# Shorter warming, weights on another queue, and loads moved behind a gather, in a mixture-of-experts, attention, mixture-of-experts kernel

## The chip, the core and the metric

The kernel runs on one core of a Trainium2 chip. The metric is device time in microseconds. TensorE (PE) multiplies matrices, VectorE (DVE), ScalarE (ACT) and GpSimd (POOL) work elementwise, SyncE (SP) issues DMA transfers. ScalarE and GpSimd issue transfers too; each issuer has a queue, and all queues share 16 DMA engines. Engines run their own instruction streams in order and meet at semaphores.

## What is computed

x is (8, 512, 128) in float32: 4096 tokens of 128 features. Three residual layers follow one another:

```python
x = x + 0.5 * ffn(layernorm(x), Wg, w1, w2)
x = x + attention(layernorm(x), wq, wk, wv, biases)      # 16 heads of 8 features, rotary positions, softmax
x = x + 0.5 * ffn(layernorm(x), Wg, w1, w2)

def ffn(x, Wg, w1, w2):                 # 16 experts, 512 hidden features, 256 places for each expert
    gate = softmax(xr @ Wg);  idx = argmax(gate, axis=1)
    loc = place of the token among the tokens of its expert, in order;  valid = loc < 256
    h = relu(dispatched @ w1[e]);  expert_out = h @ w2[e]
    return expert_out[idx, loc] * gate[idx] * valid
```

## The kernel before

**Opening.** SyncE loads x in four groups of eight tiles of 128 tokens (`load_x`, two transfers a group) and then w1 of the first four experts (`load_w1`). TensorE runs small matmuls that nothing reads (`warm_array`), averages the gate matrix, and then for each group transposes its tiles (`turn_group`), computes gate logits (`group_logits`) and counts the tokens ahead of each token in its expert (`count_group`). ScalarE copies transposed tiles out of PSUM (`keep_group`) and, behind each copy, issues a quarter of all w2 (`load_w2`). VectorE centres the gate matrix (`centre_gate`), measures group 0 for the layernorm (`measure_piece`), chooses experts (`choose_group`) and computes places (`place_group`); ScalarE and VectorE mark the places, and TensorE adds each group to a table of which token stands in which place (`add_to_table`). VectorE reads the table (`read_table`, line 612), and GpSimd gathers the rows of the first four experts. Groups go in pairs: choose 0, choose 1, place 0, place 1, then 2 and 3. `keep_array_busy` issues matmuls on constants that nothing reads, so many as its second argument says; here they are called fillers.

**First expert loop** (`pe_experts`, `dve_experts`, `pool_first_experts`). For expert n: GpSimd gathers its 256 token rows (two indirect transfers, line 798), VectorE measures and centres them (lines 830 to 850), TensorE transposes them (line 907), multiplies by w1 (line 927) and w2 (line 947), ScalarE applies the relu, VectorE scales the result (line 859), SyncE writes it to DRAM (`write_y`). Rows are gathered four experts ahead in a ring, and GpSimd issues the gather of n + 4 after the deviation of n + 2. SyncE's order in turn n of the loop is: w1 of n + 4, then the result of n, then whatever the turn carries: four of the twenty `attention_constants` in each of the turns 2 to 6 (query and key weights, value weights, value bias, eight bias pieces, eight rope pieces of 64 KB), x of batches 0, 1, 2 in the turns 4, 6, 8 (`load_x1`), and the constant rows of all three row buffers in turn 9 (`write_units`).

**Opening of the attention.** GpSimd gathers the experts' results of batch 0 (`gather_first_y`, in halves), VectorE adds and normalises, TensorE transposes and projects, VectorE rotates. Queries (c = 0) and keys (c = 1) are each split into two fp16 parts and written to DRAM rows, three slots for each side: part 0 in two slots, part 1 in one (`write_parts`, `PART_SLOTS`). SyncE writes the queries, ScalarE the keys. Each then loads its half of quad 0 (four heads) back (`load_side`). The maxima of the first two quads follow: TensorE computes a pair of score blocks (`max_pair`, line 1594), VectorE takes the maxima (line 1607). GpSimd splits the maxima of a quad into fp16 parts (`split_shift`, line 1614), which go into the score product. Batch 1 is prepared meanwhile: `prep_turn`, four `project` and `project_v`, placed by hand between the maxima.

**Batches.** Eight batches of four quads follow, then routing and the second expert loop. There, too, `load_w1` waits for `w1_used`, which the first product with w2 of expert n - 4 increments.

Of the kernel before, what the change touches and what calls it, by code (L numbers as in the profile page):

```python
# [27 lines left out]
EXPERTS, HID = 16, 512  # L28
# [71 lines left out]
def macaron_block_kernel(nc, x, wq_t, wk_t, wv_t, qk_bias, v_bias, wg, w1, w2, rope, identity, count_mats,  # L100
# [3 lines left out]
    with ExitStack() as ctx:  # L104
# [125 lines left out]
        w1_used = sem("w1_used")  # L230
# [555 lines left out]
        def load_w1(sp, n):  # L786
            k = n % UNROLL
            if n >= UNROLL:
                sp.wait_ge(w1_used, n - UNROLL + 1)
            sp.dma_start(w1_ring[:, k, :], w1[n % EXPERTS]).then_inc(w1_loaded[k], 16)  # L790
# [144 lines left out]
        def expert_out(pe, n, turn_next):  # L935

            e, k = n % EXPERTS, n % UNROLL
            if n < EXPERTS and n % UNROLL == 0:
                pe.wait_ge(w2_loaded[n // UNROLL], 16)
            pe.wait_ge(hidden_ready, 2 * n + 2)  # L940
            if n >= 2:
                pe.wait_ge(y_used, n - 1)
            for s in range(ST):
                for c in range(FC):
                    if turn_next and (s, c) == (ST - 1, 0):
                        turn_slots(pe, n + 2, (k + 2) % UNROLL)
                    i = nc.tensor.matmul(out_place(n, s), hidden[:, k % 2, c, s * P:(s + 1) * P],  # L947
                                         w2_sb[:, e, c, :], start=c == 0, stop=c == FC - 1)
                    if s == 0 and c == 0:
                        i.then_inc(w1_used, 1)  # L950
                if n >= FINELY or s == ST - 1:
                    i.then_inc(y_placed, 1)
# [557 lines left out]

        def write_part(eng, n, c, part):

            eng.wait_ge((first_part_ready, parts_ready)[part], n * 2 + (c + 1))
            if n >= ROW_BUFFERS:
                for g in range(QUADS):
                    eng.wait_ge(quad_loaded[g], loads_of((n - ROW_BUFFERS) * QUADS + g))
            first, last, step = PART_SLOTS[c][part]
            for slot in range(first, last + 1, step):
                eng.dma_start(qk_rows[n % ROW_BUFFERS, :, :, slot, :, c, :].rearrange("g h d t -> (g h) d t"),
                              parts[:, c, part, :]).then_inc(parts_written[c], 16)  # L1520
# [504 lines left out]
        def _(sp):  # L2025
            for g in range(GROUPS):
                load_x(sp, g)
            for n in range(UNROLL):
                load_w1(sp, n)
            for n in range(EXPERTS):  # L2030
# [3 lines left out]
                if 2 <= n < 7:  # L2034
                    for dst, src in attention_constants[4 * (n - 2):4 * (n - 1)]:
                        sp.dma_start(dst, src).then_inc(weights_loaded, 16)
                if n in (4, 6, 8):
                    load_x1(sp, n // 2 - 2)
                if n == 9:
                    write_units(sp)  # L2040

            sp.wait_ge(ring_cleared, 2)
            write_parts(sp, 0, 0)
            load_side(sp, 0, 0)
# [68 lines left out]
        def _(dve):  # L2113
# [9 lines left out]
            i.then_inc(ring_cleared, 1)  # L2123
            dve.wait_ge(gate_loaded, 16 * len(gate_constants))
            centre_gate(dve)
            for piece in range(3):
                measure_piece(dve, 0, piece)
# [60 lines left out]
        def _(act):  # L2188
# [4 lines left out]
            for g in range(GROUPS):  # L2193
                keep_group(act, g)
                load_w2(act, g)
# [11 lines left out]
            write_parts(act, 0, 1)  # L2207
# [13 lines left out]
        def _(pe):  # L2221
            pe.wait_ge(averaging_and_carry_set, 1)
            warm_array(pe, 20)
            pe.wait_ge(gate_loaded, 16 * len(gate_constants))
            average_gate(pe)
            warm_array(pe, 4)
# [12 lines left out]
            keep_array_busy(pe, 14, 0)  # L2239
            add_to_table(pe, 0)  # L2240
            count_group(pe, 2)
# [18 lines left out]
            keep_array_busy(pe, 102, 0)  # L2260
# [3 lines left out]
            prep_turn(pe, 1)  # L2264
            for q in range(2):
                for j in range(UNITS):
                    max_pair(pe, q, j)
                    if (q, j) in ((0, 2), (0, 3), (0, 4), (0, 5)):
                        project(pe, 1, j - 2)
                    if (q, j) == (0, 6):  # L2270
# [76 lines left out]
```

## Time and profile before

| | us |
|---|---|
| median of 3 runs | 595.88 (594.49 to 598.13) |
| the profiled execution | 595.71 |
| its span in the trace | 593.9 |
| TensorE / VectorE busy in the span | 543.1 / 436.1 |
| ScalarE / GpSimd busy in the span | 367.4 / 367.5 |

The times below are from the start of the span. In a timeline, an entry is a run of like instructions: start, sum of busy time, engine, line, operation, output and inputs, count, and in brackets the idle time of the engine before it and what ended that. An engine's name with a q is its sequencer, which issues transfers. Matmuls overlap, so a busy TensorE is not at its peak. In float32 a matmul is two passes, each an instruction. The granted clock is a share of 2.4 GHz: 1.00 is 2.4, 0.50 is 1.2.

### The profile page before, as it was taken

Reading aid. Unit: us, or ns where it says so; the run is one execution under the profiler, and the core shown is the slowest. Engines: PE = TensorE matmul, PEld = TensorE weight load, DVE = VectorE, ACT = ScalarE, POOL = GpSimd, SP = SyncE. Lnnn points to the kernel's source line nnn. Section 1 sums busy time; section 2 is a strip of 40 time slices with the busy share of each in tenths; the row PEclk is TensorE's granted clock in tenths of the full one; section 3 lists DMA queues with packets and bytes.
Section 4 is the critical chain, followed back from the end, with each engine's and each line's share of the span. In section 5 each row is a group of like instructions: output and inputs, shape, how many; then the busy total and the mean of one; then the engine's idle time right before and its main releaser. Section 6 shows DMA issues by size and latency. Waiting matters only on the chain.

```text
span 593.9 us, 13325 instructions
## 1 busy us (share of the span) xinstructions
PE 543.1 (91%) x5046; PEld 299.8 (50%) x5046; DVE 436.1 (73%) x941; ACT 367.4 (62%) x524; POOL 367.5 (62%) x576
## 2 busy tenths in 40 slices
PE   9889979999989999999999999999999999999995
PEld 8769878965322323332322332322323232789995
DVE  4844545386988888988988988988999991236663
ACT  2623333112378788888888888888888889134442
POOL 1166768838765685787788788666642604227775
PEclk9889999999899999999999999999999999999998
DMA  9814554122225042042042142131231200125541
GB/s 266 243 36 112 168 183 143 46 80 81 63 87 193 20 131 63 24 133 79 28 131 72 36 132 73 52 100 66 55 100 49 55 20 23 35 65 139 146 128 33
DMA packets 50754, 54.77 MB, mean 92 GB/s; under 512 B 7462, under 2 KB 35903, under 8 KB 50690
## 3 DMA queue, kind: packets, MB, share of 16 engines
q1 hardware_dynamic: 41932, 38.45, 22.3%
q0 software_dynamic: 4096, 8.18, 4.8%
q10 hardware_dynamic: 4662, 7.29, 4.1%
q8 instruction: 40, 0.66, 0.5%
q14 instruction: 24, 0.20, 0.1%
HBM read 32.84 MB, written 18.15 MB: 86 GB/s over the span
## 4 chain that ended last, share of the span: by engine, by line
PE 51%; ACT 16%; POOL 6%; issue 6%; DVE 3%; DMA 0%; POOLq 0%; ACTq 0%; DVEq 0%
ACT probs L1670 15%; PE psum L1684 13%; PE psum L1661 7%; PE psum L1594 6%; PE psum L947 6%; PE psum L927 5%; PE psum L371 4%; DVE neg_max L1607 3%; PE psum L1446 3%; POOL prep_xn L1404 2%; POOL prep_y L1195 1%; PE psum L1462 1%; PE psum L1699 1%; POOL prep_rstd L1396 1%; PE psum L907 1%
## 5 line engine op out<-in xcount | busy, mean ns | idle before, releaser
L1607 DVE TENSOR_REDUCE neg_max<-psum 128x2 f32<-128x1024 f32 x256 | 303.4, 1220 | 34.9 <-PE psum L1594 31.6
L1670 ACT ACTIVATE probs<-psum 128x1024 f32<-128x1024 f32 x256 | 256.8, 1022 | 58.7 <-PE psum L1661 56.1
L1684 PE MATMUL psum<-probs,v_ring 128*32 128x256 f32 x2048 | 164.5, 392 | 5.3 <-issue 3.3
L1594 PE MATMUL psum<-qk_ring 24*128 24x512 f16 x512 | 99.0, 386 | 17.7 <-ACT probs L1670 13.5
L1661 PE MATMUL psum<-qk_ring 26*128 26x512 f16 x512 | 99.8, 386 | 1.3 <-DVE neg_max L1607 0.6
L1661 PEld LDWEIGHTS psum<-qk_ring 26*128 26x128 f16 x512 | 24.1, 91 | 107.8 <-issue 68.9
L1684 PEld LDWEIGHTS psum<-probs,v_ring 128*32 128x32 f32 x2048 | 41.7, 108 | 57.8 <-issue 47.1
L947 PE MATMUL psum<-w_sb,hidden 128*128 128x128 f32 x512 | 66.8, 275 | 0.0
L947 PEld LDWEIGHTS psum<-w_sb,hidden 128*128 128x128 f32 x512 | 64.4, 192 | 1.7
L927 PE MATMUL psum<-slot_xn_t,w_ring 128*128 128x256 f32 x256 | 63.5, 392 | 0.9 <-ACT slot_xn_t L956 0.9
L371 PE MATMUL psum<-counters 128*128 128x256 bf16 x491 | 58.1, 275 | 0.0
L960 ACT ACTIVATE hidden<-psum 128x512 f32<-128x512 f32 x64 | 36.3, 589 | 30.4 <-PE psum L927 30.4
L1594 PEld LDWEIGHTS psum<-qk_ring 24*128 24x128 f16 x512 | 24.6, 91 | 54.4 <-ACT probs L1670 35.7
L927 PEld LDWEIGHTS psum<-slot_xn_t,w_ring 128*128 128x128 f32 x256 | 47.8, 197 | 7.2 <-ACT slot_xn_t L956 1.7
L371 PEld LDWEIGHTS psum<-counters 128*128 128x128 bf16 x491 | 47.1, 99 | 7.9 <-issue 2.5
L775 POOL DMA_INDIRECT slots<-stage,dest x32 | 32.2, 1007 | 17.4 <-DVE dest L684 9.3
L972 POOL DMA_INDIRECT out<-new_rows x32 | 32.2, 1006 | 17.3 <-issue 13.6
L798 POOL DMA_INDIRECT slot_rows<-x,token_of x32 | 33.2, 1038 | 12.7 <-issue 8.1
L956 ACT COPY slot_xn_t<-psum 128x256 f32<-128x256 f32 x32 | 11.9, 373 | 43.7 <-PE psum L907 43.6
L1195 POOL DMA_INDIRECT prep_y<-y_rows,y_row_of x32 | 33.6, 1050 | 8.6 <-issue 7.6
L1480 POOL TENSOR_TENSOR proj<-proj,rope_sb 128x512 f32<-128x512 f32 x28 | 35.2, 1281 | 2.5 <-DMA proj<-proj 1.4
L842 POOL TENSOR_TENSOR slot_rstd<-slot_spread,minus_half 128x2 f32<-128x2 f32 x32 | 23.2, 728 | 18.5 <-DVE slot_spread L850 18.1
(196 smaller groups left out, 583.7 us busy)
## 6 DMA issues: line engine op xcount, KB each, us to landing
w_ring<-w SPq DMA_DIRECT2D x32, 256.0 KB, 2.9
qk_ring<-qk_rows SPq DMA_DIRECT2D x31, 256.0 KB, 2.6
qk_rows<-parts SPq DMA_DIRECT2D x45, 128.0 KB
proj<-proj SPq DMA_DIRECT2D x24, 128.0 KB, 2.1
slots<-stage ACTq DMA_DIRECT2D x4, 584.0 KB, 3.0
slot_rows<-slots SPq DMA_DIRECT2D x16, 146.0 KB, 2.3
probs<-x SPq DMA_DIRECT2D x8, 256.0 KB, 5.4
y_rows<-new_rows SPq DMA_DIRECT2D x16, 128.0 KB, 2.4
```

Of the source, the lines that this page charges most:

```text
L371: nc.tensor.matmul(psum[:, bank, 0:2 * P], counters[:, 0, :], counters[:, :, :].rearrange("p a b -> p (a b)"), start=True, stop=True)
L798: pool.indirect_dma_start(out=slot_rows[:, k, s, 0:D], out_offset=None, in_=x[:, :], in_offset=bass.IndirectOffsetOnAxis(ap=token_of[:, s, ...
L927: i = nc.tensor.matmul(psum[:, 2 + 2 * (k % 2) + c // 2, (c % 2) * CAP:(c % 2 + 1) * CAP], w1_ring[:, k, c * P:(c + 1) * P], slot_xn_t[:, ...
L947: i = nc.tensor.matmul(out_place(n, s), hidden[:, k % 2, c, s * P:(s + 1) * P], w2_sb[:, e, c, :], start=c == 0, stop=c == FC - 1)
L960: nc.scalar.activation(hidden[:, k % 2, c:c + 2, :], psum[:, 2 + 2 * (k % 2) + c // 2, :].rearrange("p (c n) -> p c n", c=2), ACT.Relu).th ...
L1195: pool.indirect_dma_start(out=prep_y[:, n % 2, t, :], out_offset=None, in_=y_rows[:, :], in_offset=bass.IndirectOffsetOnAxis(ap=y_row_of[: ...
L1480: unit.tensor_tensor(proj[:, 2 * c + side, :], proj[:, 2 * c + side, :], rope_sb[:, c, side, :], ALU.mult).then_inc(rope_step, 1)
L1594: i = nc.tensor.matmul(psum[:, ring_bank(("max", q, j)) + pair, :], qk_ring[rows, g, 0, tile * P:(tile + 1) * P], qk_ring[rows, g, 1, :], ...
L1607: nc.vector.tensor_reduce(neg_max[:, q % 2, 2 * par:2 * par + 2, tile], psum[:, bank:bank + 2, :], AX.X, ALU.max, negate=True).then_inc(ma ...
L1661: i = nc.tensor.matmul(psum[:, ring_bank(("scores", q, j)) + pair, :], qk_ring[rows, g, 1, tile * P:(tile + 1) * P], qk_ring[rows, g, 0, : ...
L1670: nc.scalar.activation(probs[:, tile, par::2, :], psum[:, bank:bank + 2, :], ACT.Exp, scale=SCALE).then_inc(scores_used, 1)
L1684: i = nc.tensor.matmul(psum[32 * head:32 * head + 32, BENCH["weighed", pair], columns], v_ring[:, q % QUADS, tile, head, :], probs[:, tile ...
```

## The change

- `warm_array` runs 11 matmuls instead of 20 ahead of the gate average, and the four behind it go.
- `load_w2` moves from ScalarE, between its copies, to SyncE, behind x and the first four w1.
- `load_w1` waits for `hidden_placed` (the product of expert n - 4 with w1 is complete) instead of `w1_used`, which goes.
- VectorE measures the first half of group 0 ahead of the wait for the gate matrix.
- TensorE counts group 2 ahead of adding group 0 to the table.
- The attention constants go three at a time in the turns 0 to 6. x of batch 0 is loaded in turn 8. x of batch 1, the constant rows and x of batch 2 are issued behind the loop, when the second half of the first gather of results has landed.
- SyncE writes one of the three slots of the keys.
- 73 fillers instead of 102 stand ahead of the first maxima; the transposes of batch 1 move behind the third pair of maxima, its projections one pair later.

```diff
 def load_w1(sp, n):
-                sp.wait_ge(w1_used, n - UNROLL + 1)
+                sp.wait_ge(hidden_placed, 2 * (n - UNROLL + 1))
 def expert_out(pe, n, turn_next):
-                    if s == 0 and c == 0:
-                        i.then_inc(w1_used, 1)
+        def write_slot(eng, n, c, part, slot):
+            eng.wait_ge((first_part_ready, parts_ready)[part], n * 2 + (c + 1))
+            eng.dma_start(qk_rows[n % ROW_BUFFERS, :, :, slot, :, c, :].rearrange("g h d t -> (g h) d t"),
+                          parts[:, c, part, :]).then_inc(parts_written[c], 16)
 # SyncE
+            for c in range(EXPERTS // UNROLL):
+                load_w2(sp, c)
             for n in range(EXPERTS):
                 if n + UNROLL < EXPERTS:
                     load_w1(sp, n + UNROLL)
                 write_y(sp, n)
-                if 2 <= n < 7:
-                    for dst, src in attention_constants[4 * (n - 2):4 * (n - 1)]:
+                if n < 7:
+                    for dst, src in attention_constants[3 * n:3 * (n + 1)]:
                         sp.dma_start(dst, src).then_inc(weights_loaded, 16)
-                if n in (4, 6, 8):
-                    load_x1(sp, n // 2 - 2)
-                if n == 9:
-                    write_units(sp)
+                if n == 8:
+                    load_x1(sp, 0)
+            sp.wait_ge(half_gathered[1], 16 * 2)
+            load_x1(sp, 1)
+            write_units(sp)
+            load_x1(sp, 2)
             sp.wait_ge(ring_cleared, 2)
             write_parts(sp, 0, 0)
+            write_slot(sp, 0, 1, 0, 2)
             load_side(sp, 0, 0)
 # VectorE
+            measure_piece(dve, 0, 0)
             dve.wait_ge(gate_loaded, 16 * len(gate_constants))
             centre_gate(dve)
-            for piece in range(3):
-                measure_piece(dve, 0, piece)
+            measure_piece(dve, 0, 1)
+            measure_piece(dve, 0, 2)
 # ScalarE
                 keep_group(act, g)
-                load_w2(act, g)
...
-            write_parts(act, 0, 1)
+            write_slot(act, 0, 1, 0, 0)
+            write_slot(act, 0, 1, 1, 1)
             load_side(act, 0, 1)
 # TensorE
-            warm_array(pe, 20)
+            warm_array(pe, 11)
             pe.wait_ge(gate_loaded, 16 * len(gate_constants))
             average_gate(pe)
-            warm_array(pe, 4)
...
             keep_array_busy(pe, 14, 0)
+            count_group(pe, 2)
             add_to_table(pe, 0)
-            count_group(pe, 2)
             keep_array_busy(pe, 6, 0)
...
-            keep_array_busy(pe, 102, 0)
+            keep_array_busy(pe, 73, 0)
...
-            prep_turn(pe, 1)
             for q in range(2):
                 for j in range(UNITS):
                     max_pair(pe, q, j)
-                    if (q, j) in ((0, 2), (0, 3), (0, 4), (0, 5)):
-                        project(pe, 1, j - 2)
-                    if (q, j) == (0, 6):
+                    if (q, j) == (0, 2):
+                        prep_turn(pe, 1)
+                    if (q, j) in ((0, 3), (0, 4), (0, 5), (0, 6)):
+                        project(pe, 1, j - 3)
+                    if (q, j) == (0, 7):
                         project_v(pe, 1)
```

## Rows read from the trace of the kernel before

**Rows 1.** Timeline of TensorE in the first 15 us.

```profile
1.04 7.14 PE L377 MATMUL psum<-averaging 128*128 128x128 f32 x40 [1.04 <-DVE carry L2115]
...
9.13 1.91 PE L432 MATMUL psum<-ident,probs 128*128 128x128 f32 x16
...
11.36 3.75 PE L450 MATMUL psum<-wg_centred,probs 128*128 128x64 f32 x32 [0.32 <-ACT probs L441]
```

**Rows 2.** Stretches, line 377 alone: stretch, length, busy (passes), granted clock, DMA, GB/s.

```profile
1.00:5.88 4.88, 4.84 (x22) 4.84 (x23) 1.00 0.81 219
...
6.30:8.00 1.70, 1.70 (x17) 1.69 (x16) 1.00 1.17 288
```

**Rows 3.** Line 2004, the two x transfers of group 1, issued at 1.8 and 2.3.

```profile
DMA to landing us min/median/max: 4.6/4.8/5.1
```

**Rows 4.** DMA issues: queue, count, KB, us to landing; issued at 1.22.

```profile
wg_sb<-wg ACTq DMA_DIRECT2D x1, 8.0 KB, 3.8
```

**Rows 5.** Timeline from 17 to 32: ScalarE, VectorE, and ScalarE's queue.

```profile
17.59 4.54 ACTq L2009 DMA_DIRECT2D w_sb<-w  x1
...
22.26 1.30 ACT L527 ACTIVATE probs<-place_iota,all_loc 128x256 bf16<-128x256 bf16 x3 [3.81 <-issue]
...
25.70 0.29 DVE L502 TENSOR_TENSOR group_place<-psum,carry 128x128 f32<-128x128 f32 x1 [1.59 <-PE psum L492]
...
31.52 0.19 DVE L612 COPY token_tile<-psum 128x32 f32<-128x32 f32 x1 [1.08 <-PE psum L601]
```

**Rows 6.** Stretches: length, busy of PE, PEld, DVE, ACT, POOL, granted clock, DMA.

```profile
36.00:38.00 2.00, 0.51 (x5) 0.21 (x3) 0.93 (x5) 0.00 (x0) 1.70 (x2) 1.00 0.25 66
...
40.00:41.00 1.00, 0.37 (x2) 0.00 (x0) 0.93 (x6) 0.59 (x1) 0.69 (x2) 0.62 0.24 66
...
47.00:48.00 1.00, 1.00 (x11) 1.00 (x10) 0.00 (x0) 0.48 (x1) 0.90 (x1) 0.96 0.29 74
...
80.00:82.00 2.00, 0.00 (x0) 0.00 (x0) 1.24 (x8) 0.00 (x0) 0.00 (x0) 1.00 0.49 157
```

**Rows 7.** Waits from 48 to 110: us in total, times, longest.

```profile
PE psum L907 <- DVE slot_xn L847: 4.7, 5, 2.7
```

**Rows 8.** Timeline from 73 to 81: SyncE's queue and VectorE.

```profile
73.25 2.59 SPq L2036 DMA_DIRECT2D rope_sb<-rope  x4
...
78.67 1.82 SPq L790 DMA_DIRECT2D w_ring<-w  x1
...
80.69 0.49 DVE L830 BATCH_NORM_STATS2 slot_stats<-slot_rows 128x6 f32<-128x128 f32 x2 [3.48 <-DMA slot_rows<-x,token_of]
```

**Rows 9.** Line 1190, x of batches 0 to 2, in the expert loop.

```profile
DMA to landing us min/median/max: 2.7/4.5/9.9
```

**Rows 10.** Timeline from 119 to 131: VectorE and SyncE's queue.

```profile
119.18 0.61 DVE L1244 SCALAR_TENSOR_TENSOR x_rows<-prep_y,weight_of,x_rows 128x128 f32<-128x128 f32 x2 [0.87 <-DMA prep_y<-y_rows,y_row_of]
...
127.49 1.84 SPq L1519 DMA_DIRECT2D qk_rows<-parts  x3
...
130.61 1.13 DVE L1232 SCALAR_TENSOR_TENSOR x_rows<-prep_y,weight_of,x_rows 128x128 f32<-128x128 f32 x4
```

**Rows 11.** Timeline from 127 to 150: the first maxima and what is ahead.

```profile
127.67 11.30 PE L371 MATMUL psum<-counters 128*128 128x256 bf16 x102
...
130.06 1.91 ACTq L1519 DMA_DIRECT2D qk_rows<-parts  x3
...
136.01 0.36 ACTq L1550 DMA_DIRECT2D qk_ring<-qk_rows  x1
...
139.77 21.59 DVE L1607 TENSOR_REDUCE neg_max<-psum 128x2 f32<-128x1024 f32 x19 [4.03 <-PE psum L1594]
...
149.00 0.20 POOL L1614 TENSOR_SCALAR shift_whole<-neg_max 128x16 f32<-128x16 f32 x1 [1.10 <-DVE neg_max L1607]
```

**Rows 12.** Waits of SyncE's queue: us in total, times, longest.

```profile
SPq L1562 <- DMA qk_ring<-qk_rows: 2.1, 1, 2.1
```

**Rows 13.** Page, part 2: GB/s in 40 equal slices of the span.

```profile
GB/s 266 243 36 112 168 183 143 46 80 81 63 87 193 20 131 63 24 133 79 28 131 72 36 132 73 52 100 66 55 100 49 55 20 23 35 65 139 146 128 33
```

More of the change, by code:

```diff
@@ L229, in macaron_block_kernel @@
         w1_loaded = [sem(f"w1_loaded{k}") for k in range(UNROLL)]
-        w1_used = sem("w1_used")
         slots_loaded = [sem(f"slots_loaded{k}") for k in range(UNROLL)]
```

## The prediction

> **What bounds the kernel now.** I read the chain of waits first: it runs through the opening (routing, up to the first gather), the first expert loop, the opening of the attention, eight attention batches and the second expert loop, one after another, so what a stage saves ahead of the batches reaches the end. The batches and the second loop are hardly touched. Then the timeline and the stretches of each of the first three stages.
>
> In the opening TensorE warms up before it does anything: 40 passes from 1.04, the first transposes at 9.13, the first gate logits at 11.36 [rows 1]. The passes change pace: 22 by 5.88, then 17 in 1.7 us [rows 2]. The inputs were there sooner: the gate matrix by 5.0 (1.22 + 3.8) [rows 4], x of group 1 by 7.4 (2.3 + 5.1) [rows 3]. Later, ScalarE spends 4.54 us issuing the last piece of the second weights and starts its marks at 22.26; table group 0 waits for the marks, the counts of group 2 stand behind it on TensorE, and VectorE idles 1.59 for them before 25.70 [rows 5].
>
> In the expert loop TensorE waited five times for VectorE's centred rows, 4.7 us in all and 2.7 at the worst [rows 7]; the gathered rows that VectorE centres came late. Before that, TensorE stands still between the filling matmuls and the first rows (0.51 busy in 36 to 38); its grant falls within 40 to 41 (mean 0.62) to the 1.2 GHz level and is back at the other shortly after 47 [rows 6].
>
> At the opening of the attention, TensorE fills from 127.67 for 11.30, and VectorE's nineteen maxima run without a gap from 139.77 [rows 11], so their start is what counts. SyncE waited 2.1 us for the key half, which ScalarE issued at 136.01 [rows 11, 12]: quad 0 was complete at 138.1.
>
> **Shorter warming.** Eleven warming matmuls are 22 passes, so they end at 5.88 [rows 2], near the change of pace, and the four behind the gate average go. The average then runs at about 6.0, group 0 turns from 6.1 to 7.1 (half of the 1.91 in [rows 1]), group 1 from 7.4, when it lands, to 8.4. Logits start at 8.4 instead of 11.36: 2.95 us. VectorE now measures group 0's first half ahead of the gate; that falls in its wait for TensorE's average and costs nothing; without that cover it would stand behind the average as before, and still ahead of the logits.
>
> **Second weights on SyncE.** Four issues leave ScalarE. On SyncE they stand behind x and the first four w1, and ahead of w1 of expert 4, which is not wanted until expert 0 has used its own, after the gather that follows 31.52. If that cover went, the 4.54 of [rows 5] would be the price. ScalarE's marks of group 0 now start when VectorE has the places. With the counts of group 2 put ahead of the table as well, the 1.59 in front of 25.70 goes. Behind it VectorE's places, ScalarE's last marks and the table read at 31.52 [rows 5] keep their spacing. Opening: 2.95 + 1.59 = 4.5. Bounds: 1.6, if the warming gains nothing, and 4.5; I take 4.5, since each input has a landing time.
>
> The 46 fillers and the gap behind them stay as long as they were, so I leave the half-clock stretch where it is relative to the gather. It lasts about 6.8 us and costs somewhat under half of that, 3; bounds of this item 0 and 3 less.
>
> **w1 released by the hidden layer.** The wait passes one expert earlier on SyncE; TensorE never waited for w1 in [rows 7], so the value is only that w1 is out of the way of the gathers. Taken as 0; the increment removed from TensorE is 0.
>
> **Loads leave the expert loop.** The worst stall is readable: four rope pieces issued from 73.25, x of batch 1 behind them, w1 whose issue alone took 1.82 at 78.67, and rows that VectorE got only at 80.69 after 3.48 of waiting [rows 8]. The x load in this backlog took 9.9 to land, another 2.7 [rows 9]. The change takes from the loop x of batches 1 and 2 and the three constant rows (5 x 256 KB) and x of batch 0 from its place among the constants, and deals the twenty constants three a turn instead of four, from turn 0. Gain: 0 to 4.7. The heavy stall needs rope and x together; but rope's 512 KB stays, spread over three turns, and x of batch 0 now sits where x of batch 2 sat. I leave 1.0 of the 4.7 and take 3.7.
>
> The Trainium skill (DMA: Bandwidth & Descriptors, Why a DMA increments its semaphore by 16 and not by 1) says that a DMA runs on as many engines, up to 16, as divide the slowest dimension of both its sides. A rope piece is read as (2, 8, 1024), so by the rule two engines carry all of it. The 9.9 agrees with such a backlog. By the rule three pieces a turn still keep these two engines full and late gathers go on: that is the second rival below.
>
> **Loads behind the opening gather.** SyncE now waits for the second half of y of batch 0 (VectorE uses it at 119.18), then issues five transfers ahead of the query rows at 127.49 [rows 10]. The quickest x load landed after 2.7 [rows 9], of which its 256 KB at 266 GB/s [rows 13] are 1.0; so the five flow from about 121 and, being 1.28 MB, for 4.9, until 126. The y gathers of batch 1 run meanwhile; their rows are wanted at 130.61 [rows 10]. So there is cover of about 1.5 us ahead of the query rows and more for the gather. Price 0; if the cover goes, 1 to 2 us on the maxima.
>
> **Opening maxima.** Quad 0 was complete at 138.1, but TensorE filled to 139.0 (127.67 + 11.30) and turned batch 1 before its first maximum; VectorE began at 139.77. With 73 fillers (29 fewer, at 0.11 each 3.2 us) and the turn moved behind the third pair, maxima begin about 0.4 after the quad: 1.2 us. One key write goes from ScalarE to SyncE, so the last of ScalarE's three issues of 1.91 / 3 starts 0.6 sooner, and so does the load: 1.8 together. Bounds: below 1.1, for GpSimd's split of quad 0 at 149.00 had waited only 1.10 for the maxima [rows 11] and then holds the quads behind; above 3.7, where the 73 fillers end at 135.7 and the first maximum runs at 136.1. I take 1.8, nearer to the row that limits it: GpSimd's work for batch 1 ahead of that split moves up with TensorE too, if less. Batch 1's projections come one maximum later relative to the maxima; they feed GpSimd alone, ahead of the same split, and are in that bound.
>
> **Sum.** 4.5 + 3.7 + 1.8 = 10.0. The profiled execution took 595.7 (span 593.9, and 1.8 around it), the median is 595.9. 595.7 - 10.0 = 585.7; I say **585.5**. With 4.7 from the loop and 3.7 from the maxima it is 582.8, with 1.8 and 1.1 it is 588.3: its own range.
>
> **Rivals.**
>
> *The half-clock stretch does not come back.* Everything moves by 4.5 us, and TensorE's standstill of 80 to 82 left the grant at 1.00 [rows 6]. Then 3 less: 582.5. Against it: the gap itself is the same. The Trainium skill (TensorE: Matmul & The Clock Gate, Part 1) says that the monitor runs freely and isn't reset by the kernel's start, so an equal gap need not fall alike; no row here shows that.
>
> *The rope pieces go on blocking.* Spread over three turns, they keep the late engines busy all the same. If only 1 of the 4.7 comes back: 595.7 - 4.5 - 1.0 - 1.8 = 588.4.
>
> *The clock rises late.* With 22 passes and then pauses while x lands, TensorE may stay at 1.2 GHz. The first two groups' transposes and logits (1.91 + 3.75 [rows 1]) would take twice as long, 5.7 more, of which 0.9 hides in the wait for group 1: 4.8, so 590.3; if groups 2 and 3 pay too, 595.1. It cancels the opening's gain once both groups of the first pair are slow. Against it: the pace changed about 6, where the warming now ends.
>
> *Spreading multiplies the collisions (slower).* Seven turns carry constants instead of five. If each delayed its gather like the worst wait, 2.7, the loop would pay 18.9 instead of 4.7: 595.7 - 4.5 - 1.8 + 14.2 = 603.6. It decides from 1.6 us a turn ((4.7 + 6.3) / 7). Against it: the small bias pieces and single weights move little.
>
> **How the numbers follow.** Forecast 0.42, no half clock 0.24, rope blocks 0.20, late clock 0.07, collisions 0.04, other mishaps in the moved loads 0.03 (587 to 592). The range goes below from the half-clock rival with the full 4.7 and 3.7 (579.8), and 1.8 further, half of what the three runs before lie apart, to 578; above to the lower late clock, 590.5. It leaves out some 1.3 in 10. One per cent, 6 us, is about what a measurement of this kernel tells from no change; faster by more means below 589.9: 0.42 + 0.24 + 0.18 = 0.84. Within 1%: 0.12. Slower: 0.04.
>
> **What would show it.** First logits at 8.4, no idle in front of the placing of group 2, and the table read at 27.0; waits of VectorE for gathered rows of at most 1 to 2 us in all, and no x load of 9.9; the first maximum at 129.8 (139.77 less 1.8 and the 8.2 of the earlier stages), with no gap in the maxima. It is wrong if transposes run at the slow pace after the warming, if the stalls move to turns 4 to 8 instead of going, or if the query rows land later behind the moved loads.

## The result and the profile after

The changed kernel took **585.62 us** (584.65 to 586.62) against 595.64 for the kernel before on the same chip: a ratio of 0.9831 with a 95% interval of 0.9802 to 0.9859, so 8.4 to 11.8 us less. The prediction said 585.5. The profiled execution took 585.26 with a span of 583.4, against 595.71 and 593.9. The number was right. The terms behind it were right in part, and their errors cancelled, which is luck. Both spans cut at the same events, one profiled execution of each:

| stage (us) | before | after | difference | forecast |
|---|---|---|---|---|
| start to table read | 31.52 | 26.77 | -4.75 | -4.5 |
| to the first centred rows | 6.29 | 6.31 | 0.0 | 0 |
| to the first subtraction of the expert loop | 11.32 | 9.77 | -1.55 | 0 |
| to the sixteenth subtraction | 59.58 | 57.26 | -2.32 | -3.7 |
| to the first maximum | 31.06 | 28.54 | -2.52 | -1.8 |
| to the first maximum of batch 7 | 308.50 | 309.07 | +0.57 | 0 |
| to the end | 145.6 | 145.7 | +0.1 | 0 |

"Subtraction" is the name that the expectations use for VectorE's last step on an expert's rows (`new_rows`); it is in fact the scaling of the expert's result, a multiplication. There is one every 3.73 us when nothing waits; this is called the beat. The sixteen, before and after (start of the first and of the last at the end of the times):

```profile
L859 DVE TENSOR_TENSOR new_rows<-psum,slot_rstd x16: 424/425/426, 49.1 to 108.7; 128x256 f32<-128x256 f32 x16
```

```profile
L858 DVE TENSOR_TENSOR new_rows<-psum,slot_rstd x16: 424/425/426, 42.8 to 100.1; 128x256 f32<-128x256 f32 x16
```

The opening of the kernel after, timeline of TensorE and VectorE (start, length, engine, line, operation; idle time before in brackets):

```profile
1.04 4.66 PE L376 MATMUL psum<-averaging 128*128 128x128 f32 x22 [1.04 <-DVE carry L2123]
...
7.25 1.09 PE L431 MATMUL psum<-ident,probs 128*128 128x128 f32 x8 [0.49 <-DMA probs<-x]
8.18 3.68 PE L449 MATMUL psum<-wg_centred,probs 128*128 128x64 f32 x32
...
20.76 0.28 DVE L501 TENSOR_TENSOR group_place<-psum,carry 128x128 f32<-128x128 f32 x1
...
26.77 0.19 DVE L611 COPY token_tile<-psum 128x32 f32<-128x32 f32 x1 [1.08 <-PE psum L600]
```

Against [rows 1, 5]: logits at 8.18 instead of 11.36, transposes of group 1 waiting for x and not for the warming, no idle time ahead of the placing of group 2, the table read at 26.77 (forecast 27.0). The late-clock rival didn't come: group 1's transposes (1.09) and the logits (3.68) ran at the pace of [rows 1]. The kernel before also had a stretch at the 1.2 GHz level from 26.6 to 30.0, which is not there after; it is not part of the gain, since from the placing of group 2 to the table read there are 5.82 before and 6.01 after.

The stretches around the first expert (length, busy of PE, PEld, DVE, ACT, POOL, granted clock, DMA, GB/s):

```profile
34.00:36.00 2.00, 1.18 (x5) 0.68 (x4) 1.03 (x6) 0.69 (x2) 1.60 (x2) 0.96 0.29 66
36.00:38.00 2.00, 1.76 (x5) 1.49 (x6) 0.74 (x4) 0.65 (x2) 1.49 (x2) 0.50 0.18 45
38.00:40.00 2.00, 2.00 (x8) 1.65 (x7) 1.63 (x9) 0.69 (x2) 1.98 (x4) 0.68 0.44 88
```

The granted clock (the grant) is at the 1.2 GHz level from 35.9 to 39.3; before, it was there from 40.2 to 47.1 [rows 6].

The expert loop of the kernel after: waits from 50 to 115 (total, times, longest), and the x load in it and the two behind it:

```profile
DVE slot_stats L829 <- DMA slot_rows<-x,token_of: 4.9, 4, 2.4
...
PE psum L906 <- DVE slot_xn L846: 2.7, 3, 1.7
```

```profile
DMA to landing us min/median/max: 2.8/4.0/4.3
```

TensorE still waits 2.7 for centred rows (4.7 before, [rows 7]), VectorE 4.9 for gathered ones (8.2 before), where the prediction wanted at most 1 to 2; the load of 9.9 [rows 9] is gone.

The opening of the attention, timeline:

```profile
119.71 8.13 PE L370 MATMUL psum<-counters 128*128 128x256 bf16 x73
...
125.88 0.36 ACTq L1553 DMA_DIRECT2D qk_ring<-qk_rows  x1
...
128.22 0.61 PE L1597 MATMUL psum<-qk_ring 24*128 24x512 f16 x6 [0.38 <-DMA qk_ring<-qk_rows]
...
128.65 11.40 DVE L1610 TENSOR_REDUCE neg_max<-psum 128x2 f32<-128x1024 f32 x10 [0.87 <-PE psum L1597]
...
138.81 0.20 POOL L1617 TENSOR_SCALAR shift_whole<-neg_max 128x16 f32<-128x16 f32 x1
...
139.62 0.23 PE L1632 MATMUL psum<-ident_half,shift_parts 128*32 128x128 f16 x1 [0.55 <-POOL shift_parts L1625]
...
140.76 10.27 DVE L1610 TENSOR_REDUCE neg_max<-psum 128x2 f32<-128x1024 f32 x9 [0.71 <-PE psum L1597]
```

Fillers end at 127.8, the quad lands at 128.1, the first maximum is at 128.65 (139.77 before, [rows 11]). GpSimd's split of quad 0 no longer waits for the maxima; now the maxima wait for it, 0.71 behind the tenth.

### The profile page after: what moved, and what is told of

Same layout as the page of the kernel before. It is cut to its first block, busy times and chain, and to the rows that moved or that the text cites. A ratio compares the mean times of both kernels' runs of the same rounds, so it can differ in the third digit from the quotient of the medians.

```text
span 583.4 us, 13215 instructions
## 1 busy us (share of the span) xinstructions
PE 532.3 (91%) x4991; PEld 291.4 (50%) x4991; DVE 436.6 (75%) x941; ACT 367.4 (63%) x520; POOL 367.4 (63%) x576
## 3 DMA queue, kind: packets, MB, share of 16 engines
q0 software_dynamic: 4096, 8.18, 4.8%
## 4 chain that ended last, share of the span: by engine, by line
PE 51%; ACT 16%; POOL 9%; issue 8%; DVE 1%; DMA 1%; POOLq 0%; SPq 0%; DVEq 0%
ACT probs L1673 15%; PE psum L1687 14%; PE psum L1664 7%; PE psum L946 7%; PE psum L1597 6%; PE psum L926 6%; PE psum L370 3%; POOL prep_xn L1401 2%; POOL prep_y L1192 2%; PE psum L1443 2%; DVE neg_max L1610 1%; POOL prep_rstd L1393 1%; PE psum L1702 1%; PE psum L1459 1%; PE psum L906 1%
## 5 line engine op out<-in xcount | busy, mean ns | idle before, releaser
L926 PE MATMUL psum<-slot_xn_t,w_ring 128*128 128x256 f32 x256 | 62.2, 386 | 0.9 <-ACT slot_xn_t L953 0.9
L370 PE MATMUL psum<-counters 128*128 128x256 bf16 x462 | 54.1, 273 | 0.3 <-ACT v_flat L1467 0.3
L926 PEld LDWEIGHTS psum<-slot_xn_t,w_ring 128*128 128x128 f32 x256 | 47.1, 194 | 6.9 <-ACT slot_xn_t L953 1.7
L370 PEld LDWEIGHTS psum<-counters 128*128 128x128 bf16 x462 | 44.0, 98 | 7.7 <-issue 2.2
L1617 POOL TENSOR_SCALAR shift_whole<-neg_max 128x16 f32<-128x16 f32 x32 | 6.6, 205 | 41.8 <-DVE neg_max L1610 41.4
```

Source lines behind the costliest of these rows:

```text
L370: nc.tensor.matmul(psum[:, bank, 0:2 * P], counters[:, 0, :], counters[:, :, :].rearrange("p a b -> p (a b)"), start=True, stop=True)
L926: i = nc.tensor.matmul(psum[:, 2 + 2 * (k % 2) + c // 2, (c % 2) * CAP:(c % 2 + 1) * CAP], w1_ring[:, k, c * P:(c + 1) * P], slot_xn_t[:, ...
```

## Experiments

Each kernel is timed beside the kernel before on the same chip, some 4 to 12 times; its trace is of one execution.

**Warming alone** (p1_warm): the kernel before with

```diff
-            warm_array(pe, 20)
+            warm_array(pe, 11)
...
-            warm_array(pe, 4)
...
+            measure_piece(dve, 0, 0)
             dve.wait_ge(gate_loaded, 16 * len(gate_constants))
             centre_gate(dve)
-            for piece in range(3):
-                measure_piece(dve, 0, piece)
+            measure_piece(dve, 0, 1)
+            measure_piece(dve, 0, 2)
```

> The kernel before with the shorter warming and the earlier measuring alone; the second weights stay with ScalarE. Theory 1 (terms add up): first logits at 8.2 to 8.4 and the table read 2.95 earlier than 31.52, so 28.6, and the total 3 lower. Theory 2 (ScalarE's issue of the last second weights waits for the transfers and not for its turn): first logits at 8.2 to 8.4 all the same, ScalarE's issue grows by as much as it starts earlier and still ends near 22.1, its marks start near 22.3, and the table read stays at 31.0 to 31.6; the total does not move by more than 0.6 through the opening. In both the length of the half-clock stretch in the first experts is read: 6.8 before, 3.4 after.

598.95 against 595.95, ratio 1.0041 (1.0017 to 1.0066): slower by 1 to 4 us. ScalarE and its queue, timeline:

```profile
13.25 4.78 ACTq L2009 DMA_DIRECT2D w_sb<-w  x1
18.13 1.01 ACT L441 COPY probs<-psum 128x1024 f32<-128x1024 f32 x1 [4.01 <-issue]
...
18.49 3.55 ACTq L2009 DMA_DIRECT2D w_sb<-w  x1
22.17 1.30 ACT L527 ACTIVATE probs<-place_iota,all_loc 128x256 bf16<-128x256 bf16 x3 [3.02 <-issue]
```

Stretches:

```profile
17.00:19.00 2.00, 0.00 (x0) 0.00 (x0) 1.90 (x9) 0.87 (x2) 0.00 (x0) 1.00 1.05 296
19.00:21.00 2.00, 1.80 (x11) 1.81 (x12) 0.60 (x3) 0.14 (x1) 0.00 (x0) 0.70 1.05 291
21.00:23.00 2.00, 2.00 (x11) 1.75 (x11) 0.57 (x2) 0.83 (x3) 0.00 (x0) 0.50 1.07 294
```

Logits came at 8.47, yet the table was read at 32.29, 0.8 later than before. ScalarE's issues of the second weights still ended at 22.0, as before: they wait for the transfers, not for their turn. Started earlier, they now stand ahead of a copy that TensorE needs (18.13); TensorE stands still for the two microseconds from 17, and its grant is at 1.2 GHz from 19.8 to 26.6. Theory 2 holds at the table, but the total rose by more than its 0.6, and the opening holds only 0.8 of that. Another 2.1 in this profile lies behind batch 7's first maximum, where the second loop's first rows are loaded later; t1 (2.2), s3 (1.8), q4 and s1 (1.1) have it too. Whether the shorter warming makes it isn't shown.

**Second weights on SyncE and counts ahead, alone** (p2_w2):

```diff
                 keep_group(act, g)
-                load_w2(act, g)
...
                 load_w1(sp, n)
+            for c in range(EXPERTS // UNROLL):
+                load_w2(sp, c)
...
+            count_group(pe, 2)
             add_to_table(pe, 0)
-            count_group(pe, 2)
```

> The kernel before with the second weights on SyncE and the counts of group 2 ahead of the table of group 0, and nothing else. Theory 1 (terms add up): the idle time of 1.59 ahead of placing group 2 goes and the table read comes at 29.9. Theory 2 (the warming and this issue hide one another): ScalarE's marks start when VectorE has the places, several us ahead of 22.26, so the table read gains 1.6 to 3 alone, because the warming of 9 us is now what sets it: 28.5 to 29.9, and the two parts together give more than p1 and this one added.

594.34 against 595.95, ratio 0.9973 (0.9951 to 0.9995). ScalarE's marks start at 17.67 instead of 22.26, and the table is read at 29.36, 2.16 earlier: inside theory 2's 28.5 to 29.9, and 0.5 earlier than theory 1's 29.9. On SyncE, too, the issues of the second weights end at 22.03 (10.61 + 11.42), now without holding up a copy:

```profile
10.61 11.42 SPq L2009 DMA_DIRECT2D w_sb<-w  x3
```

With the warming added (t1, 27.05) another 2.3 goes. The gain at the table belongs to the pair.

**Both parts of the opening** (t1_opening), the two edits above together:

> The kernel before with the shorter warming and the second weights on SyncE with the counts moved, together; loads and maxima as before. Alone the first cost 3.0 and the second gained 1.6. Theory 1 (the warming pays only once ScalarE issues no weights): first logits at 8.2 to 8.8, table read at 26.8 to 27.4 instead of 31.5, total 4 to 5.5 below the kernel before, so that with 2.4 of the loads and 3.4 of the maxima the parts make up the 10. Theory 2 (the parts add): the total 1.4 above the kernel before. The loop, whose loads are the old ones, takes 59.5 to 60.6 in either.

595.58 against 596.18, ratio 0.9994 (0.9976 to 1.0013): no gain clear of noise, although the table was read at 27.05. Neither theory has this. The profiled execution took 597.63, 2 above the median, and 2.2 of it is the late rows behind batch 7 named under p1. The subtractions, then the waits from 50 to 115, then the three x loads, then two pieces of the loop (columns as above):

```profile
L859 DVE TENSOR_TENSOR new_rows<-psum,slot_rstd x16: 424/426/426, 43.3 to 105.9; 128x256 f32<-128x256 f32 x16
```

```profile
PE psum L907 <- DVE slot_xn L847: 2.7, 1, 2.7
PE psum L927 <- DMA w_ring<-w: 2.7, 1, 2.7
```

```profile
DMA to landing us min/median/max: 3.4/7.7/11.5
```

```profile
76.00:76.50 0.50, 0.50 (x4) 0.50 (x4) 0.00 (x0) 0.00 (x0) 0.50 (x1) 0.50 0.12 49
...
86.50:87.00 0.50, 0.50 (x3) 0.41 (x3) 0.00 (x0) 0.08 (x1) 0.35 (x2) 0.50 0.92 309
```

The loop took 62.6, 3.0 more than before, with two beats of 7.7 and 8.3 instead of 3.73; an x load took 11.5, and TensorE waited 2.7 for w1 (1.6 to 2.2 in p1, p2 and q2, not at all in the trace of the kernel before). The loop's extra time has a cause in the trace: behind TensorE's two waits of 2.7 its grant was at 1.2 GHz, from 74.0 to 77.4 and from 84.2 to 87.6, with TensorE busy for 2.8 and all of the 3.4. In an undisturbed piece of the loop TensorE is busy all the time (6.00 of 6.00 from 50 to 56 in the kernel before), so half the clock over 3.4 us of work costs 1.7, an estimate, and the two make 3 or so. The kernel before had a wait of 2.7 in its loop too, and its grant stayed; what decides that isn't shown. From the loop to the first maximum came another 2.4: the grant was at 1.2 GHz from 121.8 to 125.2, and the projections of batch 0, which ran there, took 1.7 longer. So in this execution the loop and the attention's opening take back what the opening saves.

**Moved loads alone** (p3_loads):

```diff
-                if 2 <= n < 7:
-                    for dst, src in attention_constants[4 * (n - 2):4 * (n - 1)]:
+                if n < 7:
+                    for dst, src in attention_constants[3 * n:3 * (n + 1)]:
...
-                if n in (4, 6, 8):
-                    load_x1(sp, n // 2 - 2)
-                if n == 9:
-                    write_units(sp)
+                if n == 8:
+                    load_x1(sp, 0)
...
+            sp.wait_ge(half_gathered[1], 16 * 2)
+            load_x1(sp, 1)
+            write_units(sp)
+            load_x1(sp, 2)
```

> The kernel before with the constants three a turn from turn 0, and x of batches 1 and 2 and the constant rows behind the opening gather. From the first to the sixteenth subtraction of VectorE (new rows) the kernel before takes 59.6 and the one after 57.3. Theory 1 (the loads do it): 57.3 here too, stalls of about 1 to 2 left at turns 6 to 9, the total 2 to 2.5 lower. Theory 2 (the loop gained because the whole loop moved against the queues): less than 1 gained. The prediction's own figure was 3.7.

593.51 against 595.95, ratio 0.9961 (0.9938 to 0.9984), 2.3 lower, as theory 1 has it; but the profiled loop took 60.18, which is theory 2's side:

```profile
L859 DVE TENSOR_TENSOR new_rows<-psum,slot_rstd x16: 424/425/426, 47.5 to 107.6; 128x256 f32<-128x256 f32 x16
```

That execution (595.55) was at the upper end of the kernel's times (591.95 to 595.63), and its loop had a stretch at 1.2 GHz, from 81.1 to 84.5, with TensorE busy throughout; without the 1.7 that this costs by the estimate above, 58.5 is left, between the theories. VectorE's worst wait in it, timeline:

```profile
79.25 0.49 DVE L830 BATCH_NORM_STATS2 slot_stats<-slot_rows 128x6 f32<-128x128 f32 x2 [3.01 <-DMA slot_rows<-x,token_of]
```

There was no x load in flight then: the last rope pieces had been issued from 71.88 on. So a gather is held up by this much without x; q3 shows that rope does it.

**The release of w1**, undone in the changed kernel (q1_w1_used) and alone in the kernel before (q2_w1_early). This is q2's edit; q1's is the reverse, and the increment of `w1_used` goes or comes back with it:

```diff
-                sp.wait_ge(w1_used, n - UNROLL + 1)
+                sp.wait_ge(hidden_placed, 2 * (n - UNROLL + 1))
```

> The changed kernel with the old release of w1: SyncE waits for the second multiplication of an expert instead of its hidden layer. Sixteen subtractions take 57.3 in the changed kernel, 59.6 before and 60.2 in the kernel with the moved loads alone, where SyncE issued w1 of turn 8 at 77.69, 1.05 behind the end of the rows' write. Theory 1 (the earlier w1 is what took the 2.3 out of the loop): 59.5 or more here. Theory 2 (the loads did it, and the run with them alone was an unlucky one): 57.5 or less here.

> The kernel before with the new release of w1 alone. Theory 1 (the earlier w1 is what counts): the sixteen subtractions take 57.5 to 58.5 instead of 59.6. Theory 2: 59.3 or more, total unchanged. Theory 3 (it needs both, the moved loads and the earlier w1): 59.3 or more here and 59.5 or more with the old release in the changed kernel.

Undone: the sixteen subtractions take 57.26, the same as in the changed kernel; the total 587.14 (585.32 to 588.70), ratio 0.9889 (0.9856 to 0.9922). Alone: 594.30 against 594.71, ratio 0.9995 (0.9976 to 1.0014), loop 60.24. The release takes nothing out of the loop, theory 2. For the total it stays open: the ratios 0.9889 and 0.9831 are 3.4 us apart, somewhat more than their joint noise of 2.6, but the release alone gains nothing and the profiles of the two show the same span, 583.4.

**Rope and biases on 16 transfer engines** (q3_rope16, on the changed kernel). The host lays the rows out as the chip holds them:

```diff
-                               + [(bias_sb[b, :], qk_bias[b, :].rearrange("(d r) c -> r d c", r=2)) for b in blocks]
-                               + [(rope_sb[b, 0, :, :].rearrange("p s t -> p (s t)"),
-                                   rope[b, :, :].rearrange("(d r) s t -> r d (s t)", r=2)) for b in blocks])
+                               (bias_sb[:, :], qk_bias)] + [(rope_sb[:, 0, s, :], rope[:, s, :]) for s in range(2)])
...
-                    for dst, src in attention_constants[3 * n:3 * (n + 1)]:
+                    for dst, src in attention_constants[n:n + 1]:
...
```

> The changed kernel with the rope rows and the biases laid out by the host in the order in which the chip holds them, so that each is read as 128 rows and all 16 transfer engines share it; seven constants, one a turn, the same bytes. Theory 1 (rope and bias pieces sit on two engines and hold the gathered rows' last packets): the stalls of turns 7 to 9 (0.9 + 1.9 + 0.6 = 3.4) go to 0.8 or less, the sixteen subtractions take 54 to 54.8, the total is 2.5 to 3.4 lower than the changed kernel, 582.2 to 583.1. Theory 2 (the volume or w1 delays the gathered rows): 56.5 or more, the total within 0.8 of 585.6.

Subtractions, then waits from 50 to 115:

```profile
L858 DVE TENSOR_TENSOR new_rows<-psum,slot_rstd x16: 424/425/426, 43.2 to 97.7; 128x256 f32<-128x256 f32 x16
```

```profile
DVE slot_stats L829 <- DMA slot_rows<-x,token_of: 1.7, 3, 0.7
PE psum L906 <- DVE slot_xn L846: 0.3, 1, 0.3
```

The loop takes 54.44, in the middle of theory 1's range; the stalls of 0.9, 1.9 and 0.6 at experts 7 to 9 are gone but for 0.16, and 0.5 is left at expert 12, whose rows are gathered in the turn of the x load. The same bytes move, in seven transfers instead of twenty. That it is the engines and not the number of transfers is read from the sixteen increments of one transfer's semaphore. In the kernel before, of the y write issued at 72.84 behind four rope pieces, of the x load issued at 75.89 behind eight, and of the gather issued at 74.61, for which VectorE waited until 80.69 [rows 8]:

```
y write:  14 increments from 74.98 to 75.46, the other 2 at 78.96 and 79.18
x load:   14 increments from 78.42 to 78.81, the other 2 at 85.80 and 85.83
gather:   12 increments from 76.97 to 77.27, the other 4 at 78.57, 78.91, 80.16 and 80.67
```

With rope on 16 engines, of the y write issued at 66.07 behind the first of its two pieces:

```
y write:  16 increments from 67.71 to 67.90
```

So two of the sixteen transfer engines were behind with rope, and what came next waited for the last of its sixteen parts. The total was 583.97 (582.62 to 584.94), 1.65 below the changed kernel, but the ratio to the kernel before is the same, 0.9828 (0.9796 to 0.9860) against 0.9831: not told apart. In the profiles the loop is 2.8 shorter and the span 1.8; 1.2 came back in batch 0 (below).

**The same in the kernel before** (s2_before_rope16), two constants a turn in turns 2 to 6, x and unit rows left in the loop:

```diff
-                    for dst, src in attention_constants[4 * (n - 2):4 * (n - 1)]:
+                    for dst, src in attention_constants[2 * (n - 2):2 * (n - 1)]:
```

> The kernel before with rope and biases on 16 engines alone, two constants a turn in turns 2 to 6; x of batches 0 to 2 and the constant rows stay in the loop. Theory 1 (rope's two engines are the whole cause of the stalls): sixteen subtractions in 54.2 to 55.5 instead of 59.6, total 4.5 to 5.5 lower. Theory 2 (x beside rope is the cause, as the prediction had it for the worst stall): 56.5 to 58, stalls of 1 or more left at the turns with x (4, 6, 8).

591.07 against 594.28, ratio 0.9944 (0.9925 to 0.9963). The loop takes 55.93 instead of 59.58; the three x loads land in 3.6 to 4.6.

```profile
L859 DVE TENSOR_TENSOR new_rows<-psum,slot_rstd x16: 424/425/426, 46.8 to 102.7; 128x256 f32<-128x256 f32 x16
```

Of the excess over the beat (5.8 before) 2.1 is left, in stalls of about 1 at experts 8 and 12. Between the theories, nearer to the first for the loop; the total, 3.2 lower, is short of its 4.5. Rope's two engines made some 3.65 of the 5.8. The rows of the experts 8 and 12 are gathered in the turns 4 and 8, which carry x loads, but these runs don't say whether the loads make what is left.

**Opening maxima alone** (p4_maxima):

```diff
-            keep_array_busy(pe, 102, 0)
+            keep_array_busy(pe, 73, 0)
...
-            prep_turn(pe, 1)
...
+                    if (q, j) == (0, 2):
+                        prep_turn(pe, 1)
...
+            write_slot(sp, 0, 1, 0, 2)
...
-            write_parts(act, 0, 1)
+            write_slot(act, 0, 1, 0, 0)
+            write_slot(act, 0, 1, 1, 1)
```

> The kernel before with 73 filling matmuls, the turn of batch 1 behind the third pair of maxima, and one key write on SyncE. Theory 1 (the after trace holds alone): from the last subtraction of the loop to the first maximum 28.5 instead of 31.1, one gap of 0.8 behind the fifth pair, so 1.9 to 2.5 off the total. Theory 2 (part of the 2.5 came from the loads that had left the loop): 30.0 or more, 1 off the total.

592.59 against 595.95, ratio 0.9932 (0.9904 to 0.9959), 3.4 to 4 lower. From the last subtraction to the first maximum 27.53 (31.06 before, 28.54 after): theory 1, and more. The gap behind the tenth maximum is there too (and in all seven traces with these maxima, 0.65 to 0.90):

```profile
145.75 11.41 DVE L1613 TENSOR_REDUCE neg_max<-psum 128x2 f32<-128x1024 f32 x10 [0.74 <-PE psum L1600]
```

**Filling the gap ahead of the first expert** (q4_fill62, on the changed kernel):

```diff
-            keep_array_busy(pe, 46, 0)
+            keep_array_busy(pe, 62, 0)
```

> The changed kernel with 62 filling matmuls instead of 46 behind the last table, so that TensorE works until the first rows are there (33.6) and the idle 1.86 goes. Theory 1 (this gap makes the grant fall): no stretch at the 1.2 GHz level between 34 and 48, from the first centred rows to the first subtraction 8.1 to 8.4 instead of 9.77, total 1.5 lower. Theory 2 (the pauses between the first expert's steps make it fall): a stretch of 3.4 or 6.8 stays, total unchanged within 0.6.

In its place theory 1 holds: no fall, and 8.23 from the first centred rows to the first subtraction instead of 9.77. The other two traces with 62 fillers, s1 and s3, have no fall there either (8.30 and 8.16); of the eleven with 46, p4 and q1 have none. The total is not lower: 586.57 (586.52 to 588.27), ratio 0.9870 (0.9844 to 0.9896), and the profiled execution is the slowest of the four. Its loop had a stretch at 1.2 GHz from 73.6 to 77.0 and took 58.89. Stretches of batch 0:

```profile
146.00:148.00 2.00, 1.42 (x12) 0.68 (x13) 2.00 (x3) 0.85 (x2) 1.73 (x4) 1.00 0.24 63
148.00:150.00 2.00, 1.81 (x14) 0.57 (x14) 2.00 (x3) 1.67 (x2) 1.33 (x3) 0.66 0.49 134
150.00:152.00 2.00, 2.00 (x21) 0.37 (x13) 1.63 (x2) 1.09 (x2) 1.00 (x1) 0.50 0.18 55
...
162.00:164.00 2.00, 2.00 (x16) 1.11 (x16) 1.54 (x2) 1.28 (x3) 1.44 (x5) 0.50 0.31 104
```

The grant fell at 148.7, behind TensorE's pauses in the maxima, and stayed at the 1.2 GHz level until 165.7 with TensorE busy throughout. Batch 0 took 44.7 instead of 42.0.

**Both edits** (s1_rope16_fill62) **and more fillers in the maxima** (s3_rope16_fill62_max):

```diff
-                        keep_array_busy(pe, 12, 1)
+                        keep_array_busy(pe, 18, 1)
...
-                        keep_array_busy(pe, 4, 1)
+                        keep_array_busy(pe, 5, 1)
```

> Both edits that each did what they were meant to in their place: rope and bias on all 16 transfer engines, and 62 filling matmuls. Theory 1 (the fall of the grant in the loop of the run with 62 came from that loop's stalls): no stretch at the 1.2 GHz level in the first experts and none in the loop; from the first centred rows to the sixteenth subtraction 62.2 to 63 (8.2 and 54.4), total 582 to 583, 1 to 2 below the 584.0 of the rope alone. Theory 2 (a stretch avoided comes later): the stretch turns up in the loop or grows in the first batch, total 583.5 to 585.

> The kernel with rope on 16 engines and 62 fillers, and in the opening maxima 18 filling matmuls instead of 12 ahead of the turn of the first shift, and 5 instead of 4 in each later pair. From its first maximum to that of batch 1 the kernels so far took 41.8 to 44.7: the longer, the longer a stretch at the 1.2 GHz level lay in it (none 42.0, 3.4 us 41.8 to 43.6, 6.8 us 44.5, 17.1 us 44.7). Theory 1 (TensorE's pauses in the maxima make the grant fall): no stretch between 125 and 175, the batch takes 41.8 to 42.2, total 1 to 2 below the kernel without these fillers. Theory 2 (the pauses come later, behind the maxima, or the added fillers delay the maxima): a stretch stays, total within 0.8 of it or above.

s1: 585.18, ratio 0.9839 (0.9805 to 0.9873). Centred rows to sixteenth subtraction took 62.9 and the loop ran at 2.4 GHz, as theory 1 says; batch 0 had the long stretch again (145.0 to 162.1), as theory 2 says, and took 44.47; a later batch lost 2.6 with another stretch (308.8 to 312.3). s3: 585.03, ratio 0.9842 (0.9812 to 0.9873); no stretch around 148, one at 161.5 to 164.9, batch 0 43.81: theory 2. Neither is told apart from the changed kernel.

## Why the prediction came out right, point by point

**Warming and weights, 4.5: the size right, the working wrong.** Measured 4.75 at the table. That trace is the earliest of the seven with this opening (26.77 to 27.42); against the five with the old one (31.4 to 31.8) they gain 4.4 on average. The prediction added 2.95 and 1.59 as if each could be had alone; p1 shows the first worth -0.8 at the table, and p2 the second worth 2.16. The step that failed is the one that let the faster chain run to ScalarE's marks without asking what ScalarE does before: the warming gains only because the issue has left ScalarE. That all of it reaches the end, "one after another", isn't safe either: t1's table is 4.5 sooner and its median only 0.6 lower.

**The half-clock stretch, 0: off by 1.55, inside its bound of 3.** The term was put at 0 since the gap stays, and the 1.55 is luck of the traces. The rival, no stretch at all (582.5), is what q4 does here with the gap filled, though its total is not lower. The Trainium skill (TensorE: Matmul & The Clock Gate, Part 1) says that the monitor runs freely, so an equal gap need not fall alike, and the runs agree: the changed kernel, q1 and q3 have the same code up to the first subtraction and took 9.77, 8.32 and 9.55 from the first centred rows. The kernel before took 11.32, the longest of all; p3, p4, q2 and s2, which have its code up to there, took 8.28 to 9.51. So no gain of the change is shown here.

**w1 released sooner, 0: right for the loop** (q1, q2); open for the total.

**Loads leaving the loop, 3.7: measured 2.3.** The sixteen subtractions in all traces, by the stretches at 1.2 GHz that lie among them:

| loads | no stretch | one | two |
|---|---|---|---|
| old | 59.6, 59.9, 60.2 (before, p1, q2) | 60.6, 59.7 (p2, p4) | 62.6 (t1) |
| moved | 57.3, 57.3 (after, q1) | 60.2, 58.9 (p3, q4) | |
| old, rope on 16 engines | 55.9 (s2) | | |
| moved, rope on 16 engines | 54.4, 54.6, 55.0 (q3, s1, s3) | | |

Where the grant held, the moved loads gained 2.3 to 3.0, in kernels that have the faster opening too; moved alone they have only p3's trace, with a fall in it. The mis-sized step is "I leave 1.0 of the 4.7": the heavy stall was said to need rope and x together. And there was more to lose than the 4.7 of TensorE's waits: the loop before was 5.8 over its beat. p3 shows 3.0 of waiting with rope alone, s2 shows 3.65 going with rope's two engines and x still there, and q3 shows 2.8 more in the changed kernel. The second rival had the mechanism but let only 1.0 come back, where 2.3 did. The rule cited with it, from the Trainium skill (DMA: Bandwidth & Descriptors, Why a DMA increments its semaphore by 16 and not by 1), agrees with the 14 and 2 increments, and with the 16 together once the rows are the slowest dimension. The collisions that the slower rival feared didn't come: the stalls after are at experts 7 to 9 alone. The prediction's sign of being wrong, stalls that move to other turns instead of going, was half there: 3.4 of 5.8 is left.

**Loads behind the opening gather, 0: right.** They were issued from 111.21 on; SyncE then waited 5.0 for the query parts, sent them at 119.52, and the quad was complete 10.0 sooner than before.

**Opening maxima, 1.8: measured 2.5; then 0.6 is lost up to batch 7.** The quad was complete 1.4 sooner relative to the loop and the fillers no longer ended behind it, so the gain was nearer to what the load allowed. "No gap in the maxima" was wrong: GpSimd's split, which [rows 11] showed 1.10 from being late, became late. That was the lower bound's reason, and it cost 0.7 behind the tenth maximum rather than the whole gain. Whether the 0.6 is this gap isn't shown, since batch 0 also varies with the clock (below).

So the profiled 585.3 came out of the sum with +0.25 (opening), +1.55 (first expert), -1.4 (loop), +0.7 (maxima) and -0.6 (batches), where plus is more saved than the term said. The parts timed alone (t1 -0.6, p3 -2.4, p4 -3.4 by the medians) make 6.4, with q2's -0.4 6.8; together they made 10. The intervals of these ratios are 1.1 to 1.7 to either side, some 3 for the difference, so that the parts are worth more together is at the edge of the noise. What the traces show for it is t1, whose loop and projections lost to the clock what its opening had gained; in the changed kernel's trace the clock held there.

**Batch 0 and the clock.** From the first maximum to that of batch 1:

| stretch at 1.2 GHz | kernels | us |
|---|---|---|
| none | after | 42.0 |
| about 20 behind the first maximum, short | before, t1 | 41.8 |
| 30 to 37 behind it, short | p1, p2, p3, q1, q3, s2, s3 | 42.7 to 43.8 |
| long or double | p4, q2, q4, s1 | 44.5 to 44.7 |

Up to 2.9 us go with where the grant falls and for how long, in kernels with nearly the same code there. What decides it isn't shown. The profiled execution of the changed kernel is the one trace of fourteen without a fall there.

## What to carry to other kernels

Read a transfer by how its increments land: 14 together and 2 late was a queue on two engines here, which its bytes do not show. Before a saved microsecond is added to the sum, follow it to the next engine in its chain and to the next stage with a backlog: the shorter warming gained nothing until the weights had left ScalarE. And look up the granted clock of every stage before two traces are compared: a gap was filled in one place (q4) and the total stayed, for the clock fell in others, and p3's loop hid its gain behind one such fall. A local gain is believed when the total shows it.

## What was not expected of the hardware

TensorE ran 17 us at the 1.2 GHz level in batch 0 (q4, s1) while it was busy without a pause, and the batch took 44.7 and 44.5 against 42.0. And the issue of a weight piece takes longer as it starts earlier, since it ends when the transfers let it. ScalarE's four began at 10.27, 11.63, 16.09 and 17.59 before and took 0.9, 2.0, 1.0 and 4.5; with the shorter warming they began at 7.34, 8.73, 13.25 and 18.49 and took 0.9, 4.1, 4.8 and 3.6, ending at 22.13 and 22.04. On SyncE the last ended at 22.03 (p2) and 21.92 (after).
